# Attention whose scores are made a second time, keys by queries, in place of turning the probabilities

### What is the reference?

```python
q, k, v = (qkv[0], qkv[1], qkv[2])
attn = jnp.einsum('bnsd,bntd->bnst', q, k) * scale        # 4 images, 12 heads, 256 x 256
attn = jax.nn.softmax(attn, axis=-1)
out = jnp.einsum('bnst,bntd->bnsd', attn, v)
return jnp.einsum('bhwc,oc->bhwo', out, w_proj) + b_proj
```

### What does the change do?

The scores are made with queries on the partitions only for their maxima. The negated maxima go into the column of a spare channel (number 16 of each head's 32), are turned by two transposes a group (`fold`), and added to q; in that channel k holds a constant one. The scores are then made again with keys on the partitions (`turned_scores`), the exponentials go straight to the tile that `values` reads, and the sum of the probabilities comes from the ones column of the values, so `turn`, its copies, `row_sums` and the accumulated sums are gone. All four heads of a group are scored in one run of matmuls. VectorE takes one maximum over 128x2048 a group, spreads the sum with a shuffle, and takes a 128x256 reciprocal; GpSimd does the product. The MLP's first blocks are issued earlier at the end of the first attention.

```diff
@@ TensorE
-                    for q in range(2):
-                        for h in (2 * two, 2 * two + 1):
+                    for q in range(2):
+                        for h in range(4):
                             r = 32 * h
-                            ins = pe.matmul(ps[:, h, q * SEQ:(q + 1) * SEQ], qkT[r:r + 32, c % HT, 0, q * P:(q + 1) * P],
-                                            qkT[r:r + 32, c % HT, 1, :], start=True, stop=True)
+                            ins = pe.matmul(ps[:, h, q * SEQ:(q + 1) * SEQ], qkT[r:r + 32, c % QK, 0, q * P:(q + 1) * P],
+                                            qkT[r:r + 32, c % QK, 1, :], start=True, stop=True)
                     ins.then_inc(s_s, 1)
-                def turn(c, h):
...
-                            ins = pe.transpose(ps[:, 4 + h % 2, kt * SEQ + q * P:kt * SEQ + (q + 1) * P],
-                                               prob[:, h, q, kt * P:(kt + 1) * P], ident[:])
+                def fold(c):
+                    pe.wait_ge(s_mx, c + 1)
+                    for q in range(2):
+                        ins = pe.transpose(ps[:, 0, q * P:(q + 1) * P], nmx[:, c % 2, q, :], ident[:])
+                    ins.then_inc(s_fold, 1)
+                def turned_scores(c):
+                    pe.wait_ge(s_q2, c + 1)
+                    pe.wait_ge(s_qk, min(c + 2, end - 1) + 1)
...
+                        pe.wait_ge(s_ctxu, c)
                     for kt in range(2):
+                        for h in range(4):
+                            r = 32 * h
+                            ins = pe.matmul(ps[:, 4 + h, kt * SEQ:(kt + 1) * SEQ], qkT[r:r + 32, c % QK, 1, kt * P:(kt + 1) * P],
+                                            qkT[r:r + 32, c % QK, 0, :], start=True, stop=True)
+                    ins.then_inc(s_t, 1)
-                def row_sums(c):
...
                 for c in range(first, end):
-                    turn(c, 0)
-                    turn(c, 1)
...
+                    turned_scores(c)
+                    if c == first:
+                        fold(first + 1)
+                    if c + 2 < end:
+                        scores(c + 2)
...
+                    if c + HT < end:
+                        pair(c + HT)
+                    values(c)
+                    if c + 2 < end:
+                        fold(c + 2)
                     if c % HT == 1 and c - HT > first:
                         project(c // HT - 1)
@@ ScalarE
-                    for q in range(2):
-                        ins = act.activation(prob[:, h, q, :], ps[:, h, q * SEQ:(q + 1) * SEQ], ACT.Exp, bias=nmx[:, h, q:q + 1],
-                                             accum_out=rsum[:, c % 2, q, h:h + 1])
+                    act.wait_ge(s_t, c + 1)
+                    up_to(act, s_pv, c - 1)
+                    for two in range(2):
+                        act.activation(pT[:, c % 2, 2 * two:2 * two + 2, :], ps[:, 4 + 2 * two:6 + 2 * two, :], ACT.Exp).then_inc(s_p, 1)
@@ VectorE
+                def maximum(c):
+                    dve.wait_ge(s_s, c + 1)
+                    up_to(dve, s_fold, c - 1)
+                    dve.tensor_reduce(nmx[:, c % 2].rearrange("p q (h e) -> p h q e", e=32)[:, :, :, HD],
+                                      ps[:, 0:4, :].rearrange("p h (q k) -> p h q k", q=2), AX.X, ALU.max, negate=True).then_inc(s_mx, 1)
+                def less_maximum(c):
+                    dve.wait_ge(s_fold, c + 1)
+                    dve.tensor_tensor(qkT[:, c % QK, 0, :], qkT[:, c % QK, 0, :], ps[:, 0, 0:SEQ], ALU.add).then_inc(s_q2, 1)
+                def divisor(c):
+                    dve.wait_ge(s_ctxu, c + 1)
+                    up_to(dve, s_ctx, c - 1)
+                    dve.stream_shuffle(den[:, c % 2, :], ctxu[:, c % 2, :], [HD] * 32).then_inc(s_den, 1)
+                    dve.wait_ge(s_den, c + 1)
+                    dve.reciprocal(den[:, c % 2, :], den[:, c % 2, :]).then_inc(s_rden, 1)
@@ GpSimd
-                pool.tensor_copy(rden32[:], rden[:].rearrange("p q (h o) -> p q h o", o=1).broadcast_to([P, 2, 4, 32])).then_inc(s_rden32, 1)
+                pool.tensor_tensor(ctxn[:, it % 2, c % HT, :], ctxu[:, c % 2, :], den[:, c % 2, :], ALU.mult).then_inc(s_ctx, 1)
```

More of the change, by code:

```diff
@@ L27 @@
 WR = 112
+QK = 4
 HALF = T // 2
@@ L189, in program @@
         vaug = sb("vaug", [P, NT, HEADS, 32], F32, sbk)
[L190 to L195, removed]
+        qkT = sb("qkT", [P, QK, 2, SEQ], F32, sbk)
+        nmx = sb("nmx", [P, 2, 2, P], F32, sbk)
+        den = sb("den", [P, 2, SEQ], F32, sbk)
         ctxu = sb("ctxu", [P, 2, SEQ], F32, sbk)
@@ L264, in norm_turn, with projected_in @@
             return n * NQT + q
-        def pair_bank(c):
-            return c % GROUPS if c % GROUPS < HT else 6
+        def projected_in(it):
+            return 7 if it % NB == NB - 1 else 2
         FIRST, LOOPED = XB + SKEW, (XT - XB - SKEW) // XB * XB
@@ L447, in _ @@
             pool.wait_ge(s_x1, 4)
-            for ap, value in ((vaug[:], 0.0), (vaug[:, :, :, HD:HD + 1], 1.0), (lg8[:], NEG_PAD), (ones_e[:], 1.0), (mask[:, NT, :], 0.0),
+            for ap, value in ((nmx[:], 0.0), (vaug[:], 0.0), (vaug[:, :, :, HD:HD + 1], 1.0), (lg8[:], NEG_PAD), (ones_e[:], 1.0), (mask[:, NT, :], 0.0),
                               (owners[:], 0.0), (xsT[HC:HC + 1, :, 0, :], 1.0), (hsT[HC:HC + 1, :, 0, :], 1.0)):
@@ L467, in _ @@
                     ln_rstd(6, c // HT - 1 - NB)
-                rows_of_heads(c)
+                divide(c)
             ln_rstd(6, NB - 1)
@@ L491, in _, with evac_T @@
         def _(act):
-            def evac_T(n, g=None):
-                for i in range(3):
+            def evac_T(n, g=None, parts=range(3), second=2):
+                for i in parts:
                     hf, c = i // 2, i % 2
                     act.wait_ge(s_tr, 4 * n + i + 1)
-                    src, dst = ps[0:HC, i, :], xT[0:HC, c, hf * HALF:(hf + 1) * HALF]
+                    src, dst = ps[0:HC, second if hf else c, :], xT[0:HC, c, hf * HALF:(hf + 1) * HALF]
                     if g is None:
@@ L666, in mlp_gelu, with attention, pair, values @@
                     act.activation(hid[:, m, hf * HALF:(hf + 1) * HALF], ps[:, j % 4, :], ACT.Gelu).then_inc(s_g, 1)
-            evac_T(2)
-            mlp_gelu(0)
+            def attention(st, early, ending):
+                def pair(c, bank=5):
+                    act.wait_ge(s_qkp, c + 1)
+                    up_to(act, s_t, c - QK + 1)
+                    act.mul(qkT[:, c % QK].rearrange("p a n -> p (a n)"), ps[:, bank, :], HD ** -0.25).then_inc(s_qk, 1)
+                def values(q):
+                    act.wait_ge(s_v, 4 * st + q + 1)
+                    act.copy(vaug[:, 2 * q:2 * q + 2, :, 0:HD],
+                             ps[:, 3 + q, 0:2 * C].rearrange("p (a h e) -> p a h e", a=2, h=HEADS)).then_inc(s_vaug_a, 1)
+                def context(c):
+                    act.wait_ge(s_pv, c + 1)
+                    up_to(act, s_ctx, c - 1)
+                    act.copy(ctxu[:, c % 2, :], ps[:, 6, 0:SEQ]).then_inc(s_ctxu, 1)
+                def exponentials(c):
+                    act.wait_ge(s_t, c + 1)
+                    up_to(act, s_pv, c - 1)
+                    for two in range(2):
+                        act.activation(pT[:, c % 2, 2 * two:2 * two + 2, :], ps[:, 4 + 2 * two:6 + 2 * two, :], ACT.Exp).then_inc(s_p, 1)
+                first, end = st * GROUPS, (st + 1) * GROUPS
+                for c in range(first, first + HT):
+                    pair(c, 4 + c - first)
+                if st == 0:
+                    act.wait_ge(s_const, 8)
+                values(2)
+                values(3)
+                for c in range(first, end):
+                    exponentials(c)
+                    if c == end - 2:
+                        early()
+                    if c + HT < end:
+                        pair(c + HT)
+                    if c == end - 1:
+                        ending()
+                    context(c)
+            def gelus_begin():
+                mlp_gelu(0, range(2))
+            evac_T(1, col_ln1)
+            attention(0, lambda: evac_T(2, parts=range(2)), gelus_begin)
+            mlp_gelu(0, range(2, MH))
+            evac_T(2, parts=[2], second=4)
+            mlp_gelu(0, range(MH, 2 * MH))
             evac_T(3, col_ln2)
@@ L677, in _ @@
             evac_T(4)
-            attention(1)
-            evac_T(5)
+            attention(1, lambda: evac_T(5, parts=range(2)), lambda: None)
+            evac_T(5, parts=[2])
             def hidden(j, b):
@@ L843, in attention, with values @@
                 if st == 0:
-                    dve.wait_ge(s_const, 7)
-                for q in range(4):
+                    dve.wait_ge(s_const, 8)
+                def values(q):
                     dve.wait_ge(s_v, 4 * st + q + 1)
                     dve.tensor_copy(vaug[:, 2 * q:2 * q + 2, :, 0:HD],
[L848 to L861, removed]
```

(155 more changed lines are left out.)

45 lines of the change are left out of this document (21 added, 24 removed).

### Where does the old version spend its time?

The page is one execution under the profiler, slowest core; times in us unless marked ns, Lnnn a source line. Parts: engine busy times, 40 slices in busy tenths (PEclk is TensorE's granted clock), DMA queues, the critical chain, the costliest instruction groups (busy, mean ns, idle before and its releaser), DMA issues.

```text
span 775.7 us, 9556 instructions
## 1 busy us (share of the span) xinstructions
PE 669.5 (86%) x3295; PEld 417.1 (54%) x3296; DVE 445.0 (57%) x834; ACT 296.3 (38%) x676; POOL 213.3 (28%) x164
## 2 busy tenths in 40 slices
PE   5677887869778589999899999999999999982696
PEld 2222322223222476767648677667678677662695
DVE  5478999998999666666513421010025665753364
ACT  2664454355222117575531321211213766640111
POOL 2016967958766330000001000000000000003254
PEclk9956999998999679999999989999999999996698
DMA  6020110200100070000079102020000000001453
GB/s 178 0 62 3 27 30 11 52 0 14 47 0 1 0 201 0 2 1 2 2 207 326 51 0 67 1 66 1 0 1 1 1 1 2 1 1 51 116 161 106
DMA packets 17509, 34.81 MB, mean 45 GB/s; under 512 B 3957, under 2 KB 12106, under 8 KB 17162
## 3 DMA queue, kind: packets, MB, share of 16 engines
q1 hardware_dynamic: 15850, 30.41, 14.2%
q0 software_dynamic: 1616, 3.84, 1.4%
HBM read 25.68 MB, written 8.37 MB: 44 GB/s over the span
## 4 chain that ended last, share of the span: by engine, by line
PE 60%; DVE 19%; issue 8%; ACT 6%; POOL 5%; DMA 1%; DVEq 0%; POOLq 0%; ACTq 0%
PE ps L1349 13%; PE ps L1365 10%; DVE hst L796 6%; DVE ps L792 5%; PE ps L1228 5%; PE ps L1241 5%; PE ps L1253 4%; PE ps L1266 3%; ACT prob L635 3%; PE ps L1473 2%; POOL hC L430 2%; PE ps L1288 2%; PE ps L1492 2%; PE ps L1134 1%; PE ps L1168 1%
## 5 line engine op out<-in xcount | busy, mean ns | idle before, releaser
L430 POOL TENSOR_TENSOR hC<-hst,Crep 128x1024 f32<-128x1024 f32 x48 | 113.3, 2363 | 75.9 <-DVE hst L796 70.7
L796 DVE TENSOR_TENSOR_SCAN hst<-dA,ps 128x512 f32<-128x512 f32 x96 | 117.2, 1221 | 7.3 <-ACT dA L583 1.5
L635 ACT ACTIVATE prob<-ps,nmx 128x256 f32<-128x256 f32 x192 | 88.6, 477 | 63.4 <-DVE nmx L851 63.4
L1168 PE MATMUL ps<-hC,gsum 128*96 128x512 f32 x192 | 100.4, 608 | 1.5 <-POOL hC L430 1.5
L417 POOL TENSOR_TENSOR rstd<-vare,neghalf 128x2 f32<-128x2 f32 x28 | 20.1, 719 | 249.2 <-DVE vare L704 227.7
L583 ACT ACTIVATE dA<-ps,negA 128x1020 f32<-128x1020 f32 x48 | 53.3, 1110 | 90.5 <-PE ps L1151 81.2
L1349 PE MATMUL ps<-xT,ew 97*128 97x512 f32 x192 | 83.9, 592 | 0.0
L666 ACT ACTIVATE hid<-ps 128x512 f32<-128x512 f32 x60 | 35.5, 597 | 115.9 <-PE ps L1349 115.9
L966 DVE SCALAR_TENSOR_TENSOR xres<-ps,comb,xres 128x192 f32<-128x192 f32 x32 | 11.9, 413 | 112.9 <-PE ps L1365 112.9
L856 DVE COPY pT<-ps 128x512 f32<-128x512 f32 x72 | 47.5, 686 | 42.8 <-PE ps L1253 42.8
L792 DVE TENSOR_TENSOR ps<-ps,Brep 128x512 f32<-128x512 f32 x96 | 65.0, 677 | 6.5 <-PE ps L1162 6.5
(11 more groups left out here) (214 smaller groups left out, 973.4 us busy)
## 6 DMA issues: line engine op xcount, KB each, us to landing
fw<-in_fw SPq DMA_DIRECT2D x2, 2688.0 KB, 20.2
sorted_rows<-in_blank_rows SPq DMA_DIRECT2D x1, 4427.5 KB, 36.4
ew<-in_ew SPq DMA_DIRECT2D x4, 672.0 KB, 6.2
d_stk<-d_parts SPq DMA_DIRECT2D x36, 64.0 KB, 2.0
u_stk<-u_parts SPq DMA_DIRECT2D x36, 64.0 KB, 2.0
ew<-in_ew SPq DMA_DIRECT2D x4, 576.0 KB, 7.6
xr<-sorted_rows SPq DMA_DIRECT2D x23, 96.5 KB, 2.0
xs<-sorted_rows SPq DMA_DIRECT2D x23, 96.0 KB, 2.1
```

Source lines behind the costliest of these rows:

```text
L430: pool.tensor_tensor(in_scan_order(hC[:, i % NH], k), as_scanned(hst[:, i % NH], k), as_scanned(Crep[:, k % 2], k), ALU.mult).then_inc(s_h ...
L635: ins = act.activation(prob[:, h, q, :], ps[:, h, q * SEQ:(q + 1) * SEQ], ACT.Exp, bias=nmx[:, h, q:q + 1], accum_out=rsum[:, c % 2, q, h: ...
L796: dve.tensor_tensor_scan(hst[:, i % NH, half], dA[:, i % 2, 2 * hf:2 * hf + 2].rearrange("p b t -> p (b t)"), ps[:, 4 + hf, :], 0.0, ALU.m ...
L1168: pe.matmul(ps[0:DI, hf, :], gsum[:, i % NG, :], hC[:, i % NH, hf * HALF:(hf + 1) * HALF], start=False, stop=(i == NBLK - 1), skip_group_c ...
```

### What were the times without the change?

| | |
|---|---|
| median of 3 runs | 782.32 us (782.01 to 782.5) |
| time of the profiled execution | 777.5 us |
| its span in the profile | 775.7 us |
| mean granted TensorE clock | 0.937 |
| busy: TensorE matmul, VectorE, ScalarE, GpSimd | 669.5, 445.0, 296.3, 213.3 us |
| first attention, first to last group | about 290 to 386 us of the span |
| second attention, first to last group | about 598 to 693 us of the span |
| TensorE busy, 614 to 686 us | 70.21 of 72 us, granted clock 1.00 |
| VectorE and ScalarE busy, 614 to 686 us | 48.19 and 44.13 us |

### Did it help?

New time over old: 0.9604, so faster.

| | before | changed |
|---|---|---|
| median of 4 runs | 782.41 us (782.01 to 782.82) | 751.03 us (747.93 to 755.6) |
| ratio | | 0.9604, 95% interval 0.9553 to 0.9654 |
| profiled execution: time, span | 777.5, 775.7 us | 751.56, 749.8 us |
| mean granted TensorE clock | 0.937 | 0.926 |
| busy: TensorE matmul, VectorE, ScalarE, GpSimd | 669.5, 445.0, 296.3, 213.3 us | 625.2, 440.0, 243.5, 221.7 us |

The kernel became 31.4 us faster, by 4.0%. Both traces cut at the same places of the chain show where those 25.9 us come from.

What follows compares the result with a forecast made beforehand. TensorE was taken to bound both attentions: a group's period falls from 7.64 to 5.7 us, saving 40 to 45 us over 24 groups, less a few us for waits around projections. That gave 743 us, range 730 to 759.

Steps and rivals of the forecast that it cites:

- TensorE bounds both attentions: Both attentions: each group follows the last after 7.64 us, every step of the chain a matmul on TensorE.
- The second set of scores costs next to nothing: Attention groups: both sets of scores should cost about 1.1 us each, 2.2 in all, what one set cost before.
- the order of the heads decides: Scores: eight instructions of two heads take 1.13 us, sixteen of four heads 1.16 us, so four are issued together.
- heads on other partitions run side by side: Scores: the reason given for cheap four-head runs; if it fails in steady state, each set costs 2.1 us, kernel about 790.
- the sum of TensorE's work: Attention groups: turns (1.75 us) and row sums (about 0.7) go, second scores come; some 1.9 us a group saved.
- The plain period: Steady attention group: turned scores 1.1, scores 1.1, pair 2.0, values 1.0, context copy wait some 0.5; 5.7 us against 7.64.
- just cover: Attention group: first scores 1.1 and pair 2.0 us on TensorE just cover ScalarE's two exponentials of 1.1 us.
- The two folds: Attention group on TensorE: the two folds add about 0.3 us.
- The tails change little: Attention tails: shuffle, reciprocal and a GpSimd product replace spread, row sums and VectorE's product, with little change.
- A few us for new waits around the projections: Around the projections: a few us taken off the 40 to 45 us saved over 24 groups, for new waits.
- 1 to 2 us: VectorE, each group: time put down for shuffle and reciprocal, whose size no row showed, within 5.7 us available.

### Why was the prediction right, and where its sum was off?

The forecast was 743 us, between 730 and 759, and faster with chance 0.95. The kernel went from 782.41 to 751.03 us, a ratio of 0.9604 (0.9553 to 0.9654). Direction and range hold; the saving was put at 39 us and is 31.4.

**TensorE bounds both attentions: right.** Before, one group of four heads followed the last after 7.64 us, all of it TensorE's own work; in the changed kernel it is 5.87 us. The sixteen turns (1.75 us) and the row sums (0.64 us) are gone, and the two sets of scores, 1.15 and 1.07 us, cost together about what one set cost before, 2.1 us. That shorter period is the main cause of the result: the eleven steps from the first to the last multiplication by the values took 20.2 us less in the first attention (two MLP blocks of 3.6 us, now among them, taken off) and 15.7 us less in the second, while all the rest lost 10.0 of these 35.9 us in the profiled executions, whose spans differ by 25.9. Some 4 of the 10 lie ahead of the first attention and behind the second, in code that hardly differs.

**The second set of scores costs next to nothing: right in size, half right in its reason.** The forecast read from the trace that sixteen score matmuls of four heads took 1.16 us where eight of two heads took 1.13. It said that the order of the heads decides, and that heads on other partitions run side by side. The second is so. Sets of scores cost 1.07 to 1.18 us in the changed kernel. With all four heads on the same 32 partitions a run took 3.65 us at a granted clock of 1.00 and 7 us at 0.50, and the kernel 1030.9 us. Of the order only this counts, that all four heads stand in one run: with the two matmuls of each head put next to each other the runs still took 1.17 and 1.19 us, and the kernel 746.0 us. So it is the blocks of 32 partitions that work side by side, each on its own four instructions. At a clock of 1.00 it is 3.65 us on one block against 1.18 on four, 3.1 times.

**The forecast took the saving for the sum of TensorE's work: right, but only since the turns are gone.** The kernel before with nothing but its scores joined into runs of sixteen saves that same microsecond of TensorE a group, and took 789.8 us, ratio 1.0105 (1.0028 to 1.0181): the period rose to 8.05 us, with maxima, exponentials and turns of one group in a row in the trace and TensorE idle for 1.41 us. Only one such order of the engines' work was tried. The changed kernel makes its first scores two groups ahead, and its exponentials write what the values read.

**The plain period: 5.7 us forecast, 5.87 measured.** The turned scores took 1.18 us where 1.1 was put down, the values 1.05 for 1.0, and the wait for the context's copy 0.54 for 0.5; these make the 0.17 us, 3 to 4 us in all. The pair took its 2.0 us and begins 1.10 us after the turned scores, as long as the forecast gave to the first scores. But what it waits for is the first exponential, whose bank it reuses: TensorE makes the first scores meanwhile and then stands idle for 0.27 us. The forecast's "just cover" missed that wait, and by luck it costs the sum nothing. The two folds took 0.44 us, for 0.3, and lie beside the context's copy.

**The clock was no term of the sum.** In the profiled execution of the changed kernel the granted clock fell where that of before stayed at 1.00, behind both prologues (0.66 from 300 to 305 us, 0.50 from 587 to 592 us) and in the last tail (0.61 from 665 to 670 us), each time after TensorE had waited for other engines (it was busy for 2.84 of the 5 us from 295 us, 3.45 of the 5 us from 580 us and 1.21 of the 5 us from 660 us). Against traces without the fall this costs 1.7 us in each prologue, 1.2 us in the group behind the second and 2.0 us in the tail, 6.6 us together, 5.4 of them among the 10.0 us lost outside the groups.

**"The tails change little": wrong.** From the last values to the last normalisation the second attention went from 7.1 to 10.6 us. Shuffle, reciprocal and product stand in one row there, 0.44, 1.75 and 0.72 us, and TensorE, idle meanwhile, made the projection behind them in 4.17 us, at a granted clock of 0.61 from 665 to 670 us of the span. That projection took 2.19 us in the kernel before. With TensorE kept busy by transposes that nobody reads, the projection took 2.22 us and the tail 8.6 us. The first attention has blocks of the MLP, now issued earlier, on TensorE in its tail, and took 22.5 us there for 28.4, 3.6 of them moved into the groups; that the two would differ was not seen. No run put those blocks back, so what their move alone is worth is not shown.

**"A few us for new waits around the projections": the wait was named, its cost was mis-sized for the second attention.** There VectorE also normalises. Addition, statistics, shuffle, reciprocal and the maximum of 2.24 us come one after the other, and TensorE waits for the maximum. With the reciprocal replaced by a copy of 0.29 us, that attention took 99.9 us against 103.5, 2.0 us of the difference in the groups and 1.4 in the tail, and the first group after a projection was back on TensorE. The forecast had put shuffle and reciprocal at "1 to 2 us" and did not follow them into these groups; they take 2.19 us.

**The prologues were left out of the sum.** Both first maxima, 2.3 us each, must be done and turned before the exponentials are in step. To the first values that costs 2.7 us more than before in the first attention and 3.0 in the second. Of these, 1.7 us each are a fall of the granted clock, to 0.50 from 300.5 to 303.5 us and from 587 to 592 us, that comes in some executions and not in others: with the same prologue the first attention took 17.6 us to its first values where the reciprocal was replaced, against 19.3, and the second 21.5 us where the tail was filled, against 23.2. At a clock of 1.00, 1.0 and 1.3 us remain. With the prologue filled with repeated matmuls the second took 21.5 us as well, and the kernel, at 751.4 us, was no faster. What brings on that fall was not settled.

### What carries over to other kernels?

Recomputing a small matmul the other way round can be cheaper than transposing its result: turned scores of 32 rows, four heads at a time, cost 1.15 us where sixteen transposes of 128x128 cost 1.75 us and their copies held VectorE for 47.5 us and ScalarE for 14.3 us of the kernel as well. Count such matmuls by the instructions on the busiest block of 32 partitions, and not by all of them: four on each of four blocks took 1.15 us, sixteen on one block 3.65 us. Then look at both ends of the loop and at every step where another engine has a second duty: here prologues and the tail of the second attention cost 9.2 us more than before, 5.4 of them by a lower granted clock, and the reciprocal over 128x256 in each group cost the second attention 3.4 us. Look at the granted clock, too, wherever TensorE has to wait where it did not before.

### What did the runs show of the hardware that was not expected?

A VectorE reciprocal over 128x256 took 1.75 us; a copy of the same tile took 0.29 us and an addition with one operand in PSUM 0.42 us.

With all score matmuls on one block of 32 partitions the granted clock was 0.50 from 340 to 360 us of the span, a window in which TensorE was busy for 20.0 of 20.0 us. So the clock was low there while TensorE did not wait. Why it fell was not tested.

A normalisation of VectorE took far longer beside a memset of GpSimd. The timeline of the changed kernel, ahead of attention 1:

```profile
281.04 0.52 POOL L449 MEMSET nmx<- 128x512 f32 x1
281.13 3.27 DVE L711 TENSOR_SCALAR trows<-xa,mv,rstd 128x192 f32<-128x192 f32 x2 [0.29 <-POOL rstd L414]
281.62 2.99 POOL L449 MEMSET vaug<- 128x3072 f32 x2
```

and of the kernel before:

```profile
279.55 2.99 POOL L452 MEMSET vaug<- 128x3072 f32 x2
279.64 3.01 DVE L709 TENSOR_SCALAR trows<-xa,mv,rstd 128x192 f32<-128x192 f32 x2 [0.29 <-POOL rstd L417]
```

Two such normalisations take 0.67 us just before, from 280.17 us of the changed kernel, but 3.01 us beside the memset of before, and 3.27 us beside the two memsets of after, of which the first is new. The second half's transposes wait for them. No run here took the memset away, so that it is the cause is not shown.
